# Edge sums of a two-layer graph network: 32-row quarters on four column tiles in plain fp32 instead of 128-row windows

## What was changed

A window's 1536 edges are cut into four quarters of 384. One unit is 512 edges in both layers: 128 from each quarter. A quarter's destinations lie within 32 nodes of its first, so its one-hot has 32 columns, and its product writes 32 PSUM partitions of its own: four products on four column tiles. In the last layer the split into high and low parts is gone, the products of three units are issued together, and the one-hots are made on VectorE again instead of being stored and loaded. The gather buffers of that layer grow from 3 units to 6 and are freed by the products.

```diff
@@ first layer, TensorE
-            w, first, last = u // 6, u % 6 == 0, u % 6 == 5 or u == NU - 1
-            on.wait_ge(g_in(S, u % RU), 32 * (u // RU + 1))
+            w, first, last = u // 3, u % 3 == 0, u % 3 == 2 or u == NJ - 1
+            for s in (2 * u, 2 * u + 1):
+                on.wait_ge(pair_in(S, s), 32 * (s // RU + 1))
             on.wait_ge(S.onehot, u + 1)
...
-            pe.matmul(PB[w % 2][:, 0:257], b.OR[:, u % RH, 0, :], b.G[:, u % RU, 0, :], start=first, stop=False)
-            pe.matmul(PB[w % 2][:, 0:257], b.OR[:, u % RH, 1, :], b.G[:, u % RU, 1, :], start=False,
-                      stop=last).then_inc(S.edge_mm, 1)
+            for q in range(4):
+                ins = pe.matmul(PB[w % 2][Q * q:Q * q + Q, 0:257], b.OR[:, u % RH, q, :], b.G[:, (2 * u + q // 2) % RU, q % 2, :],
+                                start=first, stop=last)
+            ins.then_inc(S.edge_mm, 1)
@@ one-hots, both layers, VectorE
+def one_hots(v, c, to, u):
+    return v.tensor_tensor(to, c.iotaf[:, 0:Q].unsqueeze(1).to_broadcast([P, 4, Q]),
+                           c.REL[:, 4 * u:4 * u + 4].unsqueeze(2).to_broadcast([P, 4, Q]), ALU.is_equal)
@@ first layer, SyncE: the store of the one-hots
-        sp.dma_start(c.ord[u // 2][:, 256 * (u % 2):256 * (u % 2) + 256],
-                     b.OR[:, u % RH, :, :].rearrange("p a n -> p (a n)")).then_inc(hot_out(S, u), 16)
@@ last layer, SyncE: their load
-            sp.dma_start(b.OR2[:, j % RL, :, :].rearrange("p a n -> p (a n)").bitcast(F32), c.ord[j]).then_inc(hot_in(S, j), 16)
@@ last layer, order of the plan
-        if i:
-            put(("sum", i - 1), 1.2)
...
+        if i and (i % 3 == 0 or i == NJ):
+            w = (i - 1) // 3
+            for j in range(3 * w, i):
+                put(("sum", j), 1.2)
+            put(("evac", w), 0.3)
...
-        if i < NJ:
-            put(("low", i), 1.2)
@@ last layer, TensorE
                 for u in range(4):
-                    pe.matmul(PB[2][:, 0:264], b.OR2[:, j % RL, u, :], b.WG[0][:, j % 2, u, :],
-                              start=(first and u == 0), stop=False)
-                    ins = pe.matmul(PB[2][:, 0:264], b.OR2[:, j % RL, u, :], b.WG[1][:, j % 2, u, :],
-                                    start=False, stop=(last and u == 3))
+                    ins = pe.matmul(PB[2][Q * u:Q * u + Q, 0:264], b.OR2[:, j % RL, u, :], b.G[:, j % RP, u, 0:264],
+                                    start=first, stop=last)
@@ last layer, ScalarE and VectorE: the split
-            a.copy(b.WG[0][:, j % 2, :, :], b.G[:, j % RP, :, 0:264]).then_inc(S.high, 1)
-            v.tensor_tensor(b.WG[1][:, j % 2, :, :], b.G[:, j % RP, :, 0:264], b.WG[0][:, j % 2, :, :].bitcast(F32),
-                            ALU.subtract).then_inc(S.weighed, 1)
@@ last layer, GpSimd
         if j >= RP:
-            on.wait_ge(S.weighed, j - RP + 1)
+            on.wait_ge(S.edge_mm, j - RP + 1)
@@ sizes of the rings
-RU = 6
-RP = 3
+RU = 7
+RP = 6
...
-RL = 3
+RL = 8
```

More of the change, by code:

```diff
@@ L28 @@
 DEV = 44
-NU = 391
 NJ = 196
+NS = 2 * NJ
+Q = 32
 NPIECE = 34
@@ L179, in prep_alloc @@
     b.WB = sb("WB", [P, NW])
-    b.DV = sb("DV", [P, 2, NW])
+    b.DV = sb("DV", [P, NW])
     b.FL = sb("FL", [P, 2])
@@ L201, in prep_alloc @@
     b.PMi = sb("PMi", [P, 1], I32)
-    b.BV = sb("BV", [P, 2 * NW + 2])
-    b.DV2 = sb("DV2", [P, NV])
+    b.QH = sb("QH", [P, 4 * NW + 1], I32)
+    b.BQ = sb("BQ", [P, 4 * NW + 1])
+    b.DQ = sb("DQ", [P, 4 * NW])
+    b.NH = sb("NH", [P, NW], I32)
+    b.RW = sb("RW", [P, 1], I32)
+    b.RF = sb("RF", [P, 1])
     b.WW = sb("WW", [P, 2, D])
@@ L231, in prep_sp @@
         sp.dma_start(c.X[:, 7 * i:7 * i + 7, :], xv[:, 7 * i:7 * i + 7, :]).then_inc(c.x_in[i], 16)
-    sp.dma_start(c.HEAD[:, :], A["heads"].partition_broadcast(P)).then_inc(S.dst_in, 16)
+    sp.dma_start(c.HEAD[:, :], A["heads"].partition_broadcast(P)).then_inc(S.head_in, 16)
+    sp.dma_start(b.QH[:, :], A["quarters"].partition_broadcast(P)).then_inc(S.dst_in, 16)
+    sp.dma_start(b.NH[:, :], A["quarter_rows"]).then_inc(S.dst_in, 16)
     sp.dma_start(b.DROW[:, :], A["dst_rows"]).then_inc(S.rows_in, 16)
@@ L245, in prep_sp @@
     sp.dma_start(c.wad, b.WA[:, :, :, :].bitcast(F32)).then_inc(S.wa_out, 16)
+    sp.wait_ge(S.head_in, 16)
     sp.wait_ge(S.tab0_out, 112)
@@ L301, in prep_pool @@
     for i in range(2):
-        cols = slice(WU // 2 * i, WU // 2 * i + WU // 2)
-        po.tensor_scalar(b.DRB[:, cols], b.DRF[:, cols], b.HB[:, i:i + 1], None, ALU.subtract).then_inc(S.row_rel, 1)
+        to, of = (x[:, :].rearrange("w (i r) -> w i r", i=3)[:, :, 2 * P * i:2 * P * i + 2 * P] for x in (b.DRB, b.DRF))
+        po.tensor_scalar(to, of, b.HB[:, i:i + 1], None, ALU.subtract).then_inc(S.row_rel, 1)
 def prep_pe(nc, c, b, S):
@@ L380, in prep_dve @@
     v.memset(c.onesm[:, :], 1.0)
-    on.wait_ge(S.dst_in, 32)
+    on.wait_ge(S.dst_in, 48)
     v.tensor_copy(b.DF[:, 0:784], b.DI[:, :])
     v.memset(b.DF[:, 784:792], 8191.0)
[L384 to L399, removed]
+    v.tensor_copy(c.NODE[:, :], b.NH[:, :])
+    own.done(v.tensor_scalar(b.RW[:, :], b.it32[:, P:P + 1], Q - 1, None, ALU.bitwise_and))
@@ new lines, in prep_dve @@
+    v.tensor_copy(b.RF[:, :], b.RW[:, :])
+    own.done(v.tensor_copy(b.BQ[:, :], b.QH[:, :]))
+    own.done(v.tensor_scalar(c.NODE[:, :], c.NODE[:, :], b.RF[:, 0:1], None, ALU.add))
+    heads = b.BQ[:, 0:4 * NW].rearrange("p (w u) -> p w u", u=4)
+    v.tensor_tensor(c.REL[:, :].rearrange("p (w i u) -> p w i u", w=NW, u=4),
+                    b.DF[:, :].rearrange("p (w i u) -> p w i u", w=NW, u=4),
+                    heads.unsqueeze(2).to_broadcast([P, NW, 3, 4]), ALU.subtract)
+    v.tensor_tensor(b.DQ[:, :], b.BQ[:, 1:4 * NW + 1], b.BQ[:, 0:4 * NW], ALU.subtract)
@@ new lines, in prep_dve @@
+    own.done(v.tensor_tensor(b.DV[:, :], heads[:, :, 0], b.WB[:, :], ALU.subtract))
+    own.done(v.scalar_tensor_tensor(out=b.DV[:, :], in0=b.DV[:, :], scalar=-1.0, in1=b.DV[:, :], op0=ALU.mult, op1=ALU.max))
+    v.tensor_scalar(b.DQ[:, :], b.DQ[:, :], float(Q - 1) + 0.5, None, ALU.is_gt)
+    own.done(v.tensor_scalar(b.DV[:, :], b.DV[:, :], float(DEV) + 0.5, None, ALU.is_gt))
+    v.tensor_reduce(b.FL[:, 0:1], b.DV[:, :], AX.X, ALU.max)
+    own.done(v.tensor_reduce(b.FL[:, 1:2], b.DQ[:, :], AX.X, ALU.max))
@@ L447, in general_first_dve_tile @@
 def general_first_dve_tile(v, c, b, G, t):
-    v.tensor_scalar(b.OR[:, 0, 0, :], c.iotaf[:, :], b.RL[:, 0:1], None, ALU.is_equal).then_inc(G.onehot, 1)
+    v.tensor_scalar(b.OR[:, 0, :, :].rearrange("p a n -> p (a n)"), c.iotaf[:, :], b.RL[:, 0:1], None,
+                    ALU.is_equal).then_inc(G.onehot, 1)
     v.wait_ge(G.sum, 1)
@@ L457, in general_first_pe_tile @@
     pe.wait_ge(G.onehot, 1)
-    pe.matmul(c.PB[0][:, 0:257], b.OR[:, 0, 0, :], b.G[:, 0, 0, :], start=True, stop=True).then_inc(G.sum, 1)
+    pe.matmul(c.PB[0][:, 0:257], b.OR[:, 0, :, :].rearrange("p a n -> p (a n)"), b.G[:, 0, 0, :], start=True,
+              stop=True).then_inc(G.sum, 1)
 def general_first(nc, c, b, G, A):
@@ L598, in units @@
         waiting = []
-        for u in range(NU):
-            plan.append(("edges", u))
+        for u in range(NS):
+            if u % 2 == 0:
+                plan.append(("edges", u // 2))
             n, at = divmod(u - SPLIT0, SPLITS)
@@ L606, in units @@
             flush()
-            if u % 6 == 5 or u == NU - 1:
+            if u % 6 == 5 or u == NS - 1:
                 plan.append(("evac", u // 6))
@@ L611, in units @@
                     plan.append(waiting.pop(0))
-            if u == NU - 1:
+            if u == NS - 1:
                 plan.extend(waiting)
@@ L661, in graph @@
             for u in range(L + 2):
-                yield tile_unit(a0 + min(u, L - 1), 6, NU)
+                yield tile_unit(a0 + min(u, L - 1), 6, NS)
                 flush()
@@ L754, in interleave @@
                 break
-    while side.send(NU) is not None:
+    while side.send(NS) is not None:
         pass
@@ L785, in first_alloc @@
     b.G = sb("G", [P, RU, 2, 257])
-    b.OR = sb("OR", [P, RH, 2, P])
+    b.OR = sb("OR", [P, RH, 4, Q])
     b.WIN = sb("WIN", [P, RW, 257])
@@ L847, in fetch @@
         fetch_piece(nc, b.FWs[:, i % 2, :], pieces[i][1], S.w_in0 if i % 2 == 0 else S.w_in1)
-    def keep(u):
-        on.wait_ge(S.onehot, u + 1)
-        sp.dma_start(c.ord[u // 2][:, 256 * (u % 2):256 * (u % 2) + 256],
-                     b.OR[:, u % RH, :, :].rearrange("p a n -> p (a n)")).then_inc(hot_out(S, u), 16)
     if not fast:
@@ L875, in first_sp @@
             u, = x
-            if u < len(pieces):
-                fetch(u)
-            keep(u)
+            for i in (2 * u, 2 * u + 1):
+                if i < len(pieces):
+                    fetch(i)
         elif step == "shift":
@@ L886, in first_sp @@
         return
-    keep(NU)
-    for u in range(NU + 1 - RH, NU + 1):
-        on.wait_ge(hot_out(S, u), 16 * (u // RH + 1))
```

(89 more changed lines are left out.)

19 lines of the change are left out of this document (4 added, 15 removed).

## The computation

```python
agg = jax.ops.segment_sum(msg, dst, num_segments=n)     # first layer: rows of t1[src], feat[src] and so on
...
msg = h[src] * alpha[:, :, None]                        # attention layer
agg = jax.ops.segment_sum(msg, dst, num_segments=N)
```

## Where the time went without the edit

| what | value |
|---|---|
| median of three runs | 3155.16 us |
| span of the profiled execution | 3417.0 us |
| PE busy | 2764.8 us (81%) |
| DVE busy | 2197.8 us (64%) |
| ACT busy | 1526.0 us (45%) |
| POOL busy | 1729.7 us (51%) |
| HBM read, written | 508.86 MB, 113.37 MB |

### Its profile

How to read it: one execution, slowest core, us unless ns; L and a number is a source line. 1 busy time by engine, 2 the same in 40 slices (tenths; PEclk the granted TensorE clock), 3 DMA queues, 4 the chain that set the end, 5 groups by cost and what they waited for, 6 DMA issues and landing times.

```text
span 3417.0 us, 51688 instructions
## 1 busy us (share of the span) xinstructions
PE 2764.8 (81%) x17241; PEld 2474.2 (72%) x17241; DVE 2197.8 (64%) x5199; ACT 1526.0 (45%) x2928; POOL 1729.7 (51%) x1691
## 2 busy tenths in 40 slices
PE   8467777778767777666468899999999998999998
PEld 7246666667656666566368788898898898888887
DVE  9524444344444435755577887988988878878754
ACT  5102222223222223334135556666666666566665
POOL 0466666566666665163665554655555555554100
PEclk9979898899889888768568999999999999999999
DMA  3655455455555454037667876877777777777544
GB/s 95 187 152 173 145 160 152 143 167 151 154 161 160 149 160 142 8 102 216 166 194 239 259 234 215 256 219 230 249 218 247 238 219 235 237 222 241 157 132 141
DMA packets 369271, 625.87 MB, mean 183 GB/s; under 512 B 86045, under 2 KB 237599, under 8 KB 368995
## 3 DMA queue, kind: packets, MB, share of 16 engines
q1 hardware_dynamic: 290659, 407.24, 37.1%
q0 software_dynamic: 75168, 211.78, 22.0%
q10 hardware_dynamic: 3168, 3.42, 0.3%
HBM read 508.86 MB, written 113.37 MB: 182 GB/s over the span
## 4 chain that ended last, share of the span: by engine, by line
PE 32%; DVE 10%; issue 7%; ACT 4%; another core or an unknown queue 1%; DMA 1%; SPq 0%; POOL 0%; DVEq 0%; ACTq 0%
PE PB L117 25%; PE PB L2126 2%; PE PB L2128 2%; DVE WGl L2445 1%; DVE G L2439 1%; PE PB L2141 1%; DVE XR L2618 1%; ACT TFm L2365 1%; DVE H1l L2606 1%; ACT WGh L2292 1%; DVE H2l L2606 1%; PE PB L2153 1%; DVE YtM L122 0%; PE PB L2154 0%
## 5 line engine op out<-in xcount | busy, mean ns | idle before, releaser
L2097 POOL DMA_INDIRECT G<-tab,SRCL x784 | 859.0, 1096 | 742.3 <-DVE WGl L2445 522.5
L900 POOL DMA_INDIRECT G<-tab,SRCL x782 | 772.1, 987 | 483.7 <-issue 222.2
L2365 ACT ACTIVATE TFm<-PB,BIA,SCL 128x512 f32<-128x512 f32 (+2 forms) x416 | 313.0, 752 | 270.6 <-PE PB L117 199.0
L932 PE MATMUL PB<-G,OR 128*128 128x257 f32 x782 | 269.2, 429 | 99.4 <-DMA G<-tab,SRCL 40.3
L2292 ACT CAST WGh<-G 128x1056 fp32r<-128x1056 f32 x196 | 210.3, 1073 | 276.1 <-issue 147.7
L117 PE MATMUL PB<-H1h,MW 128*128 128x512 f32 (+2 forms) x832 | 292.7, 395 | 29.4 <-DVE H1l L2606 20.5
L117 PE MATMUL PB<-MW,H2h 128*128 128x256 f32 x1568 | 293.2, 285 | 20.1 <-DVE H2l L2606 14.5
L117 PE MATMUL PB<-YTMh,MW 128*128 128x512 f32 (+2 forms) x832 | 290.1, 397 | 4.7 <-ACT TFm L2365 3.3
L2126 PE MATMUL PB<-WGh,OR 128*128 128x264 f32 x784 | 219.0, 306 | 60.1 <-DVE WGl L2445 40.1
L117 PEld LDWEIGHTS PB<-MW,H2h 128*128 128x128 f32 x1568 | 242.9, 190 | 26.7 <-DVE H2l L2606 15.5
L933 PE MATMUL PB<-G,OR 128*128 128x257 f32 x782 | 261.1, 418 | 0.0
(11 more groups left out here) (348 smaller groups left out, 7901.4 us busy)
## 6 DMA issues: line engine op xcount, KB each, us to landing
MW<-msplit SPq DMA_DIRECT2D x312, 512.0 KB
ord<-OR SPq DMA_DIRECT2D x392, 128.0 KB
OR<-ord SPq DMA_DIRECT2D x196, 256.0 KB
ROW<-relrow SPq DMA_DIRECT2D x196, 128.0 KB
G<-tab,SRCL POOLq DMA_INDIRECT x1566
msplit<-FWs SPq DMA_DIRECT2D x68, 256.0 KB
tab<-ACC SPq DMA_DIRECT2D x7, 896.0 KB, 7.4
resd<-RSG SPq DMA_DIRECT2D x49, 128.0 KB, 2.1
```

The costliest lines, as they stand in the source:

```text
L900: po.indirect_dma_start(b.G[:, u % RU, q, 0:256], None, c.tab0, bass.IndirectOffsetOnAxis(ap=c.SRCL[:, 2 * u + q:2 * u + q + 1].bitcast(U3 ...
L932: pe.matmul(PB[w % 2][:, 0:257], b.OR[:, u % RH, 0, :], b.G[:, u % RU, 0, :], start=first, stop=False)
L2097: po.indirect_dma_start(b.G[:, j % RP, u, :], None, c.tab1, bass.IndirectOffsetOnAxis(ap=c.SRCL[:, 4 * j + u:4 * j + u + 1].bitcast(U32), ...
L2365: a.activation(b.TM[:, m, 0:n], PB[of][:, 0:n], ACT.Relu, bias=b.BIA[:, l, q:q + 1], scale=b.SCL[:, l, q:q + 1]).then_inc(relu, 1)
```

## Measured

Run time went down by 1.5%.

| | before | after |
|---|---|---|
| median | 3155.12 us (4 runs) | 3109.86 us (4 runs) |
| ratio | | 0.9852, 95% interval 0.9836 to 0.9869 |
| span of the profiled execution | 3417.0 us | 3104.2 us |
| PE / DVE / ACT / POOL busy, us | 2765 / 2198 / 1526 / 1730 | 2453 / 1900 / 1340 / 1680 |
| HBM read, written | 508.86, 113.37 MB | 457.91, 61.99 MB |

The change gains 45 us where 210 were forecast. The spans say 313 us, and that is the first thing to clear up: the profiled execution of after took what its other executions take, the one of before 262 us more. So the kernel before was profiled once more, unchanged: 3148.3 us.

The account below looks back on a forecast made before the run. It took GpSimd's gathers plus waits on the PE to bound the first layer, and the PE the last. First layer -140 us and last layer -90 us sum to -230, scaled to -210: 2945 us, range 2810 to 3110.

Parts of the forecast that it names:

- GpSimd's 262 us of idle time beyond the issue steps are waits: First layer's edge stream: these waits are mostly for the PE to free a buffer; relieving the PE gives -140 us.
- The whole sum times 3155/3417: Whole kernel: the sum of -230 us of a 3417 us trace, scaled by 3155/3417, gives -210 us.
- Products on different column tiles may overlap only in part: Both layers' 784 products each: 337 us serial, about 95 four at once, 185 to 215 if only neighbours overlap.
- Products 30 to 115 us less, and VectorE drops the split (246 us) for one-hots, so waits shrink: Last layer: PE loses 30 to 115 us, DVE swaps 246 us for some 50 us of one-hots; -90 us.
- The strongest way to slower: Last layer, PE-bound: no fp32 overlap at all, 125 us more products, about 3220 us; slower was given 0.09.

## Looking back

### Why the prediction was wrong

**The main cause.** The forecast took 210 us off, and 45 came. The kernel's first stream was already at the floor of its gathers: 782 indirect gathers of 0.985 us with 0.31 us between them (770 + 239 us) fill the 1008 us that it took before, and it took 1002 us after. All that the tiled products saved there, some 57 us of TensorE in every 300, became idle time. With the tiles taken out of the first layer alone TensorE was busy 157 us more between 140 and 1000 us, and the kernel took 3110.6 us, the time of the changed kernel. With every second gather left out, the kernels with and without the change were 131 us apart instead of 45. The measured 3109.9 us still falls within the forecast's range of 2810 to 3110, at its very end; that is luck, as the step that carried over half of the gain did not happen.

**The failed step: GpSimd's 262 us of idle time beyond the issue steps are waits, mostly for TensorE, so the first stream gains 140 us.** The rule was right (the gathers are the floor) and the time that it was set against was wrong. It came from a recorded execution of 3417 us, while the kernel's executions take 3155. A second recording had 3148 us and the first stream's idle GpSimd at 262.6 us instead of 483.7, 242.6 of it issue and 20.0 put down to TensorE. Of the forecast 140 us all but 6 were time that the ordinary execution never spent.

**The whole sum times 3155/3417, since the recorded execution was 8% longer.** This step spread the excess of the slow recording evenly over the kernel. The excess sat in the first stream, 223 of 269 us of it (1357.1 - 126.0 against 1133.5 - 125.5). The difference between span and measured time, 8%, should have been read as a warning that some stage in the trace was not the usual one.

**Products on different column tiles may overlap only in part; they cost 95 to 215 us a layer, and TensorE loses 30 to 115 us in the last one.** They overlap wholly: four fp32 products take 0.58 us and each further four 0.445 us, against 0.42 us for a single product without tiles. The Trainium skill (TensorE: Matmul & The Clock Gate, Part 3) has the span of a packed group as one product and about 4 ns for each further tile. The trace agrees for a further group (0.445 us beside 0.42), and not for a lone one (0.58). But a group alone among wide fp32r products costs 0.78 us with the late starts on both sides, 153 us for the 196 units. So the price lies within the forecast one, but for another reason than the partial overlap that was assumed: the three groups of a window stood apart. And the eight fp32r products that a group replaces cost only 0.98 us among products of their own shape, not the 1.08 of the one place that the forecast read: 39 us of TensorE, near the low end.

**Products 30 to 115 us less, and VectorE drops the split (246 us) for one-hots, so waits shrink; last layer -90 us.** It was -39 us in the traces. The terms, from kernels that differ in one of them: without the split's cast and subtract 53 to 63 us less; the one-hots on VectorE 12 to 18 us more; the sums held back to the window's end but not brought together some 10 to 15 us more, less certain, since with each unit's sums one unit behind the kernel took 3095.0 us. With the split's work put back into that kernel it took 3148.4 us, within the interval of before. So the gain in the last stream comes with the split's removal; tiles, one-hots and buffers about cancel when the split stays. The tiles are what makes that removal affordable, since the same fp32 products without them cost 145 us more. Part of the split's price may be that its one buffer stood for two. The forecast had the split as a matter of waits that shrink, without a price of its own, and it was worth more than the products; the costs of the one-hots on VectorE and of the delayed sums were not in the sum.

**The strongest way to slower: nothing overlaps, about 3220 us.** With the last layer's four products at full width the kernel took 3255.2 us, 145 us more than changed, so the mechanism and its sign were right and its condition did not hold. How its 125 us of added products give 3220, 65 us over before, was not worked out; the measured kernel was some 100 us over.

**What the change left on the table.** With the three sums really back to back the kernel took 3084.2 us; with VectorE's part of the eviction moved behind the next unit's weighing as well 3075.1 us; with more dense steps for each gather unit in the first stream too 3066.1 us, 0.9737 of before (0.9700 to 0.9774). The first step is clear of noise, the two of 9 us each are not.

### What to carry to other kernels

Before costs are read from a trace, hold its span against the measured times: where they differ by some per cent, take a second profile or expect the excess to sit in one stage, never scale it away. In a stream that one engine feeds, compare that engine's instructions in a window with its own floor (here 1.29 us a gather) before crediting any other engine's savings; relieving a busy TensorE moved the stream by 6 us while the gathers stood at that floor. Groups of narrow products on column tiles lose much of their gain where they stand alone among wide products (here 0.78 us for 0.445): issue them back to back, and look in the plan that the engine really executes whether they are.

### What was unexpected in the hardware

- Four plain fp32 products of 32 output rows, on four column tiles, add 0.445 us to a running group of them; one full-width fp32 product of the same 264 columns takes 0.42 us (eight in 3.37). Even in fp32 the tiles run side by side.
- A lone tiled fp32 group among wide fp32r products starts 0.09 us late, and the pair behind it takes 0.11 us longer. The same four products in full width start on time, and the one behind them takes 0.20 us longer (0.43 for 0.23). So this 0.20 us is not a price of the tiles. The group itself takes 0.58 us where a further one adds 0.445, and that 0.14 us was seen only with the tiles.
- One recorded execution of the same program ran 262 us (8%) longer than the rest; of the 269 us between the two recordings 223 lie in the stretch of indirect gathers, and TensorE's lower granted clock (0.904 against 0.931) accounts for little of it, as its busy time is only 64 us longer (2764.8 for 2701.3). Its cause is open.
- With less to do, TensorE's granted clock fell in the first stream from 0.95 to 0.87 of full speed (600 to 900 us), at no cost: with the full-width products in that layer the clock from 140 to 1000 us was 0.93 instead of 0.86 and the kernel took the same time.
